# Where feed-forward operands are quantized, and how their weights lie in memory

## What was changed

- `N_BEFORE = 26`: of the 44 gate and up slices 26 are quantized ahead of the feed-forward and 18 in it; of x chunk 2 is quantized ahead and chunk 3 in the feed-forward.
- `spread_pieces` raises the load that the table reckons for VectorE until the pieces reach into the last six attention blocks. The estimates of a piece are new.
- Weight slices lie in DRAM and in SBUF with the tile index innermost: the maximum over a block's tiles reads neighbouring elements, and the matmuls take their stationary operand with a stride of `nt` elements (8, 4 or 2). Slices of x and of h keep their layout.

```diff
-PIECE_US = (1.3, 1.4, 1.9, 1.25, 1.25, 1.25)
+PIECE_US = (2.0, 1.5, 1.9, 1.3, 1.3, 1.3)
+N_BEFORE = 26
...
-    later = [("x", 3, i) for i in range(4)] + [("x", 2, i) for i in range(4)]
+    later = [("x", 2, i) for i in range(4)]
...
-        late += ve - pe
+        late += load * ve - pe
         n = 0
-        while late + PIECE_US[t % 6] * 0.6 < 0.3 and (t % 6 or k < NG or (later and blk >= 98)):
+        while late + PIECE_US[t % 6] * 0.6 < 0.3 and (t % 6 or k < N_BEFORE or (later and blk >= 48)):
             if t % 6 == 0:
                 next_unit(blk)
-            late += PIECE_US[t % 6]
+            late += load * PIECE_US[t % 6]
...
+def spread_pieces():
+    load = 1.0
+    while True:
+        units, table, last = place_pieces(load + 0.02)
+        if last >= NBLK - 6:
+            return place_pieces(load)[:2]
+        load += 0.02
...
     for k in range(NPRE, NG):
-        todo.append((max(k // 2 - 3, 0), 0, 8.2, ("w", k)))
+        todo.append((max(k // 2 - 3, 0), 0, 9.0, ("w", k)))
...
+    for tq in range(4):
+        todo.append((at["G", 3, 0] - 3, 0, 9.0, ("x", 3, tq)))
...
-        late = max(late - (12.0 if s[0] == "G" else 16.0), -6.0)
+        late = max(late - (12.6 if s[0] == "G" else 17.0), -12.0)
...
+    def by_tile(flat, nt):
+        return flat.rearrange("p (m i) -> p m i", i=nt)
...
-                            ins = pe.matmul(S_p[gi % 2][:, w, :], GW[gi % 2][:, w, i, :], XB[c % 2][:, i, :],
+                            ins = pe.matmul(S_p[gi % 2][:, w, :], by_tile(GW[gi % 2][:, w, :], 8)[:, :, i], XB[c % 2][:, i, :],
...
-                        ins = pe.matmul(o_bank(di), DW[di % 2][:, i, :], hq[G_IX[c] % 2][:, i, :],
+                        t0, nt, _ = [g for g in NGROUPS if g[0] <= i][-1]
+                        w = by_tile(DW[di % 2][:, t0 * 128:(t0 + nt) * 128], nt)[:, :, i - t0]
+                        ins = pe.matmul(o_bank(di), w, hq[G_IX[c] % 2][:, i, :],
...
-            ve.tensor_reduce(m0, view.rearrange("p i m -> p m i"), axis=AX.X, op=ALU.max, apply_absolute_value=True)
+            rows = view if u[0] == "w" else view.rearrange("p i m -> p m i")
+            ve.tensor_reduce(m0, rows, axis=AX.X, op=ALU.max, apply_absolute_value=True)
```

More of the change, by code:

```diff
@@ L128, with place_pieces @@
 EARLY_PIECES = (0, 5, 4, 4, 4, 4, 2, 3)
-PIECE_US = (1.3, 1.4, 1.9, 1.25, 1.25, 1.25)
-def place_pieces():
+PIECE_US = (2.0, 1.5, 1.9, 1.3, 1.3, 1.3)
+N_BEFORE = 26
+def place_pieces(load):
     units, table, k, t = [], {}, 0, 0
     early = sum(EARLY_PIECES)
-    later = [("x", 3, i) for i in range(4)] + [("x", 2, i) for i in range(4)]
+    later = [("x", 2, i) for i in range(4)]
     def next_unit(blk):
         nonlocal k
-        if later and blk >= (48 if len(later) > 4 else 98):
+        if later and blk >= 48:
             units.append(later.pop())
@@ L183, in place_pieces @@
         t += 1
-    assert not later
-    return units, table
-QU, PIECES = place_pieces()
+    return units, table, NBLK if later or k < N_BEFORE else max(b for b in table if table[b])
+def spread_pieces():
[5 more added lines that the diff above has]
+        load += 0.02
+QU, PIECES = spread_pieces()
 NA = len(QU)
@@ L198, in place_units @@
     for k in range(NPRE, NG):
-        todo.append((max(k // 2 - 3, 0), 0, 8.2, ("w", k)))
+        todo.append((max(k // 2 - 3, 0), 0, 9.0, ("w", k)))
     for k in range(NG, len(WUNITS)):
         oc, _, nt = D_UNITS[k - NG]
-        todo.append((at["D", 2, 0] + oc - 3, 0, 2.2 + 0.75 * nt, ("w", k)))
+        todo.append((at["D", 2, 0] + oc - 3, 0, 2.6 + 0.8 * nt, ("w", k)))
     for kind, c in FFN:
@@ L207, in place_units @@
                 for tq in range(4):
-                    todo.append((at["D", c, 0] - 1, min(ready, at["G", c, NHC - 1]), 2.2 + 0.75 * nt, ("h", c, g, tq)))
+                    todo.append((at["D", c, 0] - 1, min(ready, at["G", c, NHC - 1]), 2.6 + 0.8 * nt, ("h", c, g, tq)))
     for c, after in ((0, ("G", 2, NHC - 1)), (1, ("G", 3, NHC - 1))):
@@ L277, in build_nc @@
     bo_d = inp("bo", [128, 8])
-    wg_d = inp("wg", [NHC, 128, 8, 128])
-    wu_d = inp("wu", [NHC, 128, 8, 128])
-    wd_d = inp("wd", [8, 128, NHC, 128])
+    wg_d = inp("wg", [NHC, 128, 1024])
+    wu_d = inp("wu", [NHC, 128, 1024])
+    wd_d = inp("wd", [8, 128, DI])
     y_d = nc.dram_tensor("y", [128, 8, T], F32, kind="ExternalOutput").ap()
-    wgq = scratch("wgq", [NHC, 128, 8, 128])
-    wuq = scratch("wuq", [NHC, 128, 8, 128])
-    wdq = scratch("wdq", [8, 128, NHC, 128])
+    wgq = scratch("wgq", [NHC, 128, 1024])
+    wuq = scratch("wuq", [NHC, 128, 1024])
+    wdq = scratch("wdq", [8, 128, DI])
     xn_d = scratch("xn", [2, 128, 8, 512])
@@ L357, in build_nc @@
     hq = [tile3(8192 + i * 11264, NHC, 512) for i in range(2)]
-    GW = [mem[:, o:o + 2048].rearrange("p (g i m) -> p g i m", g=2, m=128) for o in (33792, 50656)]
+    GW = [mem[:, o:o + 2048].rearrange("p (g c) -> p g c", g=2) for o in (33792, 50656)]
     st = [mem[:, 44544 + i * 512:44544 + (i + 1) * 512] for i in range(2)]
-    DW = [tile3(o, NHC, 128) for o in (30720, 39936)]
+    DW = [mem[:, o:o + DI] for o in (30720, 39936)]
     sx = [mem[:, 47104 + i * 1024:47104 + (i + 1) * 1024] for i in range(2)]
@@ L435, in pj_bank, with u_size, u_flat @@
         return ps[:, b * 512:b * 512 + 512]
-    def u_view(k):
-        nt = 8 if k < NG else D_UNITS[k - NG][2]
-        return U_t[k % 3][:, 0:nt * 128].rearrange("p (i m) -> p i m", m=128)
+    def u_size(k):
+        return 8 if k < NG else D_UNITS[k - NG][2]
+    def u_flat(k):
+        return U_t[k % 3][:, 0:u_size(k) * 128]
+    def by_tile(flat, nt):
+        return flat.rearrange("p (m i) -> p m i", i=nt)
     def u_dram(k, quantized):
@@ L444, in u_dram @@
             w, hc = GU_UNITS[k]
-            return ((wgq, wuq) if quantized else (wg_d, wu_d))[w][hc, :, :, :]
+            return ((wgq, wuq) if quantized else (wg_d, wu_d))[w][hc, :, :]
         oc, t0, nt = D_UNITS[k - NG]
-        return (wdq if quantized else wd_d)[oc, :, t0:t0 + nt, :]
+        return (wdq if quantized else wd_d)[oc, :, t0 * 128:(t0 + nt) * 128]
     def own(k):
@@ L455, in q_view @@
         if u[0] == "w":
-            return u_view(u[1]), 8 if u[1] < NG else D_UNITS[u[1] - NG][2]
+            return by_tile(u_flat(u[1]), u_size(u[1])), u_size(u[1])
         if u[0] == "x":
@@ L460, in q_view, with sq_view, over @@
         return hq[G_IX[u[1]] % 2][:, t0:t0 + nt, u[3] * 128:u[3] * 128 + 128], nt
+    def sq_view(j):
+        nt = q_view(QU[j])[1]
+        flat = sq_t[j % 2][:, 0:nt * 128]
+        return by_tile(flat, nt) if QU[j][0] == "w" else flat.rearrange("p (i m) -> p i m", m=128)
+    def over(t, j):
+        nt = q_view(QU[j])[1]
+        if QU[j][0] == "w":
+            return t.unsqueeze(2).broadcast_to([128, 128, nt])
+        return t.unsqueeze(1).broadcast_to([128, nt, 128])
     def ln_src(L):
@@ L475, in load_unit @@
                 sp.wait_ge(u_out[k % 3], 16 * (k // 3))
-            sp.dma_start(out=u_view(k), in_=u_dram(k, False)).then_inc(u_in[k % 3], 16)
+            sp.dma_start(out=u_flat(k), in_=u_dram(k, False)).then_inc(u_in[k % 3], 16)
         load_x(0)
@@ L489, in sp_prog @@
             sp.wait_ge(u_v, k + 1)
-            sp.dma_start(out=u_dram(k, True), in_=u_view(k)).then_inc(u_out[k % 3], 16)
+            sp.dma_start(out=u_dram(k, True), in_=u_flat(k)).then_inc(u_out[k % 3], 16)
             if k + 3 < NPRE:
@@ L514, in sp_prog @@
                             sp.wait_ge(ud_out[(2 * hc + w) % 3], 16 * own(2 * hc + w))
-                        sp.dma_start(out=GW[gi % 2][:, w, :, :], in_=src[hc, :, :, :]).then_inc(g_in[gi % 2], 16)
+                        sp.dma_start(out=GW[gi % 2][:, w, :], in_=src[hc, :, :]).then_inc(g_in[gi % 2], 16)
                     if gi == NHC + 1:
@@ L536, in sp_prog @@
                         sp.wait_ge(dn_pe, di - 1)
-                    sp.dma_start(out=DW[di % 2], in_=wdq[oc, :, :, :]).then_inc(d_in[di % 2], 16)
+                    sp.dma_start(out=DW[di % 2], in_=wdq[oc, :, :]).then_inc(d_in[di % 2], 16)
                     while len(pend) >= 2:
@@ L589, in load_unit @@
                 gp.wait_ge(u_out[k % 3], 16 * own(k - 3))
-            gp.dma_start(out=u_view(k), in_=u_dram(k, False)).then_inc(ud_in[k % 3], 16)
+            gp.dma_start(out=u_flat(k), in_=u_dram(k, False)).then_inc(ud_in[k % 3], 16)
         for k in range(NPRE, NPRE + 3):
@@ L595, in pool_prog @@
             gp.wait_ge(u_v, k + 1)
-            gp.dma_start(out=u_dram(k, True), in_=u_view(k)).then_inc(ud_out[k % 3], 16)
+            gp.dma_start(out=u_dram(k, True), in_=u_flat(k)).then_inc(ud_out[k % 3], 16)
             if k + 3 < len(WUNITS):
@@ L883, in squares @@
                 ac.wait_ge(qn_v, j - 1)
-            ac.activation(sq_t[j % 2][:, 0:nt * 128].rearrange("p (i m) -> p i m", m=128), view, AF.Square,
+            ac.activation(sq_view(j), view, AF.Square,
                           scale=SQ_SCALE).then_inc(qs_a, 1)
```

(14 more changed lines are left out.)

## The program it belongs to

```python
def fp4_quant_dequant(x):               # blocks of 16 along the last dimension
    xb = x.reshape(shape[:-1] + (shape[-1] // 16, 16))
    scale = jnp.maximum(jnp.max(jnp.abs(xb), axis=-1, keepdims=True) / 6.0, 1e-12)
    idx = jnp.searchsorted(_MID, jnp.abs(xb / scale))
    return (_GRID[idx] * jnp.sign(xb / scale) * scale).reshape(shape)

def fp4_linear(x, w):
    return jnp.einsum('bsk,nk->bsn', fp4_quant_dequant(x), fp4_quant_dequant(w))

xn = _layernorm(x)                       # x: (8, 2048, 1024)
s = attn(xn)                             # projections, causal softmax over 16 heads,
                                         # 4 of keys and values, layernorm, projection
gate, y = fp4_linear(xn, w_gate), fp4_linear(xn, w_up)        # 1024 -> 2816
g = _silu(fp4_linear(_silu(gate) * y, w_down))                # 2816 -> 1024
return x + s * g
```

## Where the time went without the edit

| what | value |
|---|---|
| measured time, median | 3656.7 us |
| span of the profiled execution, slowest core | 3655.4 us (cores: 3645.6 to 3655.4) |
| PE, DVE, ACT busy | 3295.3, 1975.1, 622.4 us |
| chain of waits by engine | PE 72%, DVE 16%, DVEq 7%, issue 4% |
| granted TensorE clock, mean of core 4 | 0.960 |
| PE waits for DVE's row maxima (L634 for L1147), 100 to 1500 us | 216.7 us, 100 times |
| longest wait of PE for a DMA in the feed-forward (L816) | 13.8 us |
| one slice of 1024 elements on DVE, sum of the means of its ten operations (1200 to 1500 us) | 8.8 us |
| DVE row maximum over 1024 elements of PSUM (L1147) | 1222 ns |

### Its profile

The page is one execution under the profiler, slowest core; times in us unless marked ns, Lnnn a source line. Parts: engine busy times, 40 slices in busy tenths (PEclk is TensorE's granted clock), DMA queues, the critical chain, the costliest instruction groups (busy, mean ns, idle before and its releaser), DMA issues.

```text
span 3655.4 us, 36005 instructions; the slowest of 8 cores (3645.6 to 3655.4 us)
## 1 busy us (share of the span) xinstructions
PE 3295.3 (90%) x12160; PEld 1383.6 (38%) x12160; DVE 1975.1 (54%) x2977; ACT 622.4 (17%) x798; POOL 121.7 (3%) x237
## 2 busy tenths in 40 slices
PE   4788778878888788899899999989999999999999
PEld 2333323333333222333344444434444444444444
DVE  4676677677777677531726667655632610236100
ACT  1121232222322223323111111100100100001000
POOL 0010000000000000000000001000000000000000
PEclk8999999989999889999999999999999999999999
DMA  4221122211122201000223324323222232122332
GB/s 144 92 81 52 41 64 90 83 52 35 38 93 84 70 24 44 18 27 33 89 88 119 112 101 149 116 108 108 87 78 81 101 115 83 69 81 102 122 116 85
DMA packets 84627, 299.63 MB, mean 82 GB/s; under 512 B 10080, under 2 KB 10464, under 8 KB 79712
## 3 DMA queue, kind: packets, MB, share of 16 engines
q1 hardware_dynamic: 60640, 223.91, 17.6%
q10 hardware_dynamic: 17152, 50.34, 4.2%
q0 software_dynamic: 6656, 23.07, 1.8%
HBM read 241.71 MB, written 55.57 MB: 81 GB/s over the span
## 4 chain that ended last, share of the span: by engine, by line
PE 72%; DVE 16%; DVEq 7%; issue 4%; ACT 1%; DMA 1%; SPq 0%; ACTq 0%
PE ps L802 32%; PE ps L816 17%; PE ps L661 7%; PE ps L704 6%; DVE mem L1147 4%; PE ps L681 3%; PE ps L725 3%; PE ps L634 2%; DVE mem L995 2%; DVEq L1032 2%; DVE mem L1039 1%; DVE mem L1033 1%; DVEq L1146 1%; DVEq L994 1%; DVEq L1164 1%
## 5 line engine op out<-in xcount | busy, mean ns | idle before, releaser
L802 PE MATMUL ps<-mem 128*128 128x512 f32 x2816 | 1209.5, 592 | 0.0
L802 PEld LDWEIGHTS ps<-mem 128*128 128x128 f32 x2816 | 535.9, 190 | 672.9 <-issue 672.9
L816 PE MATMUL ps<-mem 128*128 128x512 f32 x1408 | 607.8, 595 | 13.8 <-DMA mem<-wdq 13.8
L661 PE MATMUL ps<-mem 128*128 128x512 f32 x1152 | 528.8, 613 | 33.6 <-DVE mem L1124 18.1
L1147 DVE TENSOR_REDUCE mem<-ps 128x2 f32<-128x1024 f32 (+2 forms) x320 | 340.5, 1064 | 174.1 <-PE ps L634 161.6
L816 PEld LDWEIGHTS ps<-mem 128*128 128x128 f32 x1408 | 269.0, 191 | 352.3 <-issue 352.3
L894 ACT ACTIVATE mem<-ps 128x1024 f32<-128x1024 f32 (+1 forms) x320 | 282.2, 894 | 501.1 <-PE ps L685 494.1
L1262 DVE TENSOR_TENSOR mem<-mem,ps 128x512 f32<-128x512 f32 x88 | 60.5, 688 | 540.3 <-PE ps L802 515.7
L634 PE MATMUL ps<-mem 64*128 64x512 bf16 (+3 forms) x640 | 122.5, 373 | 248.5 <-DVE mem L1147 225.2
L661 PEld LDWEIGHTS ps<-mem 128*128 128x128 f32 x1152 | 220.3, 197 | 319.1 <-issue 318.6
L681 PE MATMUL ps<-mem 64*128 64x512 f32 (+3 forms) x1280 | 306.3, 555 | 23.9 <-DVE mem L1180 17.6
(11 more groups left out here) (74 smaller groups left out, 1526.9 us busy)
## 6 DMA issues: line engine op xcount, KB each, us to landing
mem<-wgq SPq DMA_DIRECT2D x88, 512.0 KB, 3.6
mem<-wuq SPq DMA_DIRECT2D x88, 512.0 KB, 4.5
mem<-wdq SPq DMA_DIRECT2D x32, 1408.0 KB, 6.3
mem<-wq ACTq DMA_DIRECT2D x32, 512.0 KB, 3.7
mem<-wo ACTq DMA_DIRECT2D x32, 512.0 KB, 3.8
mem<-wg SPq DMA_DIRECT2D x22, 512.0 KB, 3.5
mem<-wu SPq DMA_DIRECT2D x22, 512.0 KB, 3.7
wgq<-mem SPq DMA_DIRECT2D x22, 512.0 KB, 2.6
```

Source lines behind the costliest of these rows:

```text
L661: ins = pe.matmul(bank, w[:, i, :], src[:, i, :], start=(i == 0), stop=(i == 7))
L802: ins = pe.matmul(S_p[gi % 2][:, w, :], GW[gi % 2][:, w, i, :], XB[c % 2][:, i, :], start=(i == 0), stop=(i == 7))
L816: ins = pe.matmul(o_bank(di), DW[di % 2][:, i, :], hq[G_IX[c] % 2][:, i, :], start=(i == 0), stop=(i == NHC - 1))
```

## Forecast, written ahead of the run

Ahead of the feed-forward, to about 1830 us, VectorE and TensorE bound the time in turn, behind it TensorE alone. 3657 - 160 (attention) + 30 (10 collisions, 20 feed-forward) = 3527 us, between 3440 and 3615 us.

## On the chip

The kernel now needs 2.3% less time.

The changed kernel takes 3574.4 us (median), 0.977 of the time before (95% interval 0.9755 to 0.9788): 82 us less.

The account below looks back on a forecast made before the run.

Parts of the forecast that it names:

- The attention part: Ahead of the feed-forward, half of TensorE's idle 253 us and perhaps 70 us of low clock comes back: 160 us gained.
- The strided maximum: Reduction of a weight slice, read along the line, falls from 1.92 us to near 1.23; 18 us less VectorE work.
- The weight loads: In the feed-forward, loads reading every eighth element grow from 190 to 300 ns, still hidden behind matmuls of 430 ns.
- The feared other side: Strided weight load exceeds 430 ns or holds up moving reads: 50 ns on each of 4224 matmuls, 3738 us; slower 0.11.
- The feed-forward: 194 us more VectorE work fits into its first 630 us, but slices come just ahead of use: 20 us lost.
- The seam: After 1400 us, in the last attention blocks, where slices newly land: 10 us lost to new collisions.

## Review

### Why the prediction was right in direction and too high in gain

The prediction was 3527 us (3440 to 3615), faster; measured were 3574.4 us. It holds the time in its range, and the gain was 82 us where it had 130.

**How the sum stayed in the range.** It added up a gain of 150 us ahead of the feed-forward (160 less 10 for collisions) and a loss of 20 in it; measured were 190 and 107. Forecasting 40 us too little gain and 87 too little loss, it was helped by the first against the second. With the second alone the sum would have been 3527 + 87 = 3614 us, one below the top of the range, so it is in part luck that the time lies well inside.

**What caused the measured outcome.** Three parts add up, measured one on top of the other in this order. The new layout alone moves the first gate matmul from 1745.3 to 1725.2 us. Layout and new placing together, with all 52 slices still ahead of the feed-forward, move it to 1650.2 us and take 3562.5 us in all: 96 us below the kernel before (3658.1 in the same comparison), more than the whole change brings. Moving 22 slices (18 of weights, 4 of x) into the feed-forward then gains another 95 us ahead of it and loses 107 in it. So the kernel is faster because its pieces of quantization are spread more evenly over the attention blocks (75 us) and a maximum reads neighbouring elements (20 us); the move itself, as made, costs 12 to 13. With the feed-forward's estimates corrected it pays: 3499.5 against 3562.5 us. The new placing has new prices of the pieces and a raised load for VectorE, and no run shows what each of them is worth.

**The attention part (predicted gain 160 us).** It had reckoned that 194 us of VectorE work leave, that a third of the rest lands behind 1400 us, and that half of TensorE's idle time and low clock comes back. The feed-forward started 190 us earlier, so the term was 30 us too small, and its cause was half misread. Only 95 us come with the slices that leave; 75 come from placing the same work evenly and 20 from the layout. The evidence was in the trace of the kernel before: from 100 to 1400 us TensorE idle for 253 us where VectorE was busy 937, and VectorE busy only 214 of the next 430. With the layout alone VectorE was busy 922 us in the first stretch, TensorE completed 5655 matmuls there at a granted clock of 0.91 and waited 205.9 us in all for the softmax row maxima. With the new placing as well VectorE was still busy 913 us, and it was 6202 matmuls, a clock of 0.94 and 148.7 us. Two smaller figures were off. The prediction said that some 250 us of work go from the first stretch, but its own parts (194, a third of 30 slices at 8.8, and 18) make 300; the 250 did not enter its sum. And 5 of the 30 slices landed behind 1400 us, not 10; attention now ends at 1536.

**The strided maximum (predicted 1.92 to about 1.23 us).** Right: 1.22 us. The Trainium skill, "SBUF — State Buffer", section "Door 1: The DMA port swizzle", says that memory serves lines of 16 bytes and that every access that crosses to a new line pays; the trace agrees, as the maximum over 1024 elements took VectorE 1.92 us at a stride of 512 bytes and 1.22 us over neighbouring elements.

**The weight loads (predicted about 300 ns, hidden).** Right: 313 ns at the median, and with the new layout alone 2816 matmuls took 1211.1 us against 1211.7 before. The feared other side, 50 ns shown on each matmul, did not occur. The Trainium skill, "TensorE: Matmul & The Clock Gate", section "Step-by-step: what each phase is for", says that weight loads have a read port of their own and are pulled ahead of running matmuls; the trace agrees, as loads of 313 ns ran beside matmuls of 430 ns and added nothing to them.

**The feed-forward (predicted loss 20 us).** This step failed: it lost 107. The prediction compared sums, 194 us of new work with the free time of the first 630 us, and took the fit for enough. But the host table fills every step as full as its estimates allow, as early as it can, and the estimates were low. One gate and up step takes TensorE 13.74 us. A step with one full slice takes VectorE 11.26 us: 8.69 for the slice, 0.78 for the gate times up product, and 1.79 idle behind ScalarE's square of that slice and silu of that step. The table counted 12.6 us of the step as free for slices, where 13.74 less the 2.57 of product and idle time leaves 11.2. VectorE fell behind, TensorE waited 18 times for the product (65.4 us), and its granted clock was 0.95 instead of 0.98 up to the first down step, where the same matmuls were busy 23 us longer. With those estimates alone corrected and the same slices in the feed-forward, the waits were 2.6 us, the feed-forward 1934 us and the kernel 3499.5 us. The sums were thus right that the work fits; 83 of the 107 us came from how densely it was packed, and the cause of the other 24 stays open.

**The seam (predicted 10 us of new collisions after 1400 us).** No such loss showed in the stretch up to 1536 us, where TensorE was busy 132.7 of 136 us. Instead 19.1 us were lost right behind it: the last slice placed ahead of the feed-forward is a weight, it is finished only behind the last head, and the first gate matmuls wait until it is stored and the weights are read. The new placing brings this and not the slices that leave: before, the last slice was one of x and there was no such wait, while layout and placing with all 52 slices ahead already waited 17.6 us. With its last three operations put earlier, the wait was gone and the feed-forward began at 1537.4 instead of 1555.5 us. This is part of what ahead of the feed-forward was called 190: the last attention matmul came 209 us earlier.

### What to carry to other kernels

When filler work shares an engine with a tight chain, first spread it by the chain's own slack: here that gave 75 us with nothing removed, and moving work across the seam into the feed-forward cost 12 us until the steps there had been priced, and then gave 63. A sum of free time says that work fits, not that it can be packed densely: price a step by its length on the trace in a full stretch, with the round trip to the other engine in it. And test the parts of a change singly, as the part that names it may be the one that costs.

### What the runs showed of the hardware

A weight load of 128 x 128 f32 took 190 ns from neighbouring elements, 195 ns with a stride of 2 elements, 308 ns with a stride of 4 and 313 ns with a stride of 8. In the down steps of the kernel with the new layout alone, groups of 8, 8, 4 and 2 tiles follow one another, with two loads for each tile. The rows show one such step, from 2909.6 us on: 31 of the 32 loads of the groups of 8, then the 8 loads of the group of 4, then the 4 of the group of 2 (minimum, median and maximum in ns).

```profile
L835 PEld LDWEIGHTS ps<-mem x31: 312/313/315, 2910.1 to 2923.0; 128*128 128x128 f32 x31
L835 PEld LDWEIGHTS ps<-mem x8: 307/308/309, 2923.4 to 2926.4; 128*128 128x128 f32 x8
L835 PEld LDWEIGHTS ps<-mem x4: 195/196/197, 2926.8 to 2928.1; 128*128 128x128 f32 x4
```

So a stride of 8 bytes costs next to nothing, and one of 16 bytes nearly as much as one of 32. At 0.43 us a matmul none of it showed in the time.
